# Second attention's output projection: fp32 matmuls replaced by three fp32r products of high and low parts

## Chip, cores and metric

One Trainium2 chip, the kernel on one core. The metric is the device time of the program in microseconds (us), median of three runs.

## The reference, cut to what matters

A block of two layers on `x` (32 sequences of 128 tokens, 128 features) with a context of 32 x 120 tokens: a gated cross attention with 16 heads of 8, a gated ternary feed-forward, a gated cross attention with 16 heads of 64, and a gated mixture of 8 experts. The change touches the second attention:

```python
q = (x @ Wq).reshape(B, N, HEADS, DIM_HEAD)          # HEADS 16, DIM_HEAD 64
k = (context @ Wk).reshape(B, M, HEADS, DIM_HEAD)
v = (context @ Wv).reshape(B, M, HEADS, DIM_HEAD)
attn = jax.nn.softmax(jnp.einsum('bihd,bjhd->bhij', q, k) * SCALE, axis=-1)
out = jnp.einsum('bhij,bjhd->bihd', attn, v).reshape(B, N, INNER)    # INNER 1024
return out @ Wo                                                     # Wo 1024 x 128
# outside: x = x + tanh(g_xattn[1]) * that
```

## The kernel before

It is written engine by engine: each of TensorE, ScalarE, VectorE, GpSimd and the DMA queue of SyncE has one program, with semaphores between them. Four stages follow one another: first attention, feed-forward, second attention, experts. Each stage is a software pipeline over the 32 sequences (over 39 blocks of sorted rows in the experts). The order inside a step is written out by hand in a function of each engine, `attn1(it, turn, slot)` for the second attention; `staged_quads` runs it with four steps unrolled in a loop.

The second attention's step `it` on TensorE (function `attn1`, from L807): scores of sequence `it` (L825, 32 records, banks 0 to 3), which first wait until both halves of `o1T` of sequence `it-2` are out of banks 0 and 1 (the semaphore `oT`); transposes of two quarters of the probabilities of `it-1` (L844); a quarter of the q projections of the next pair; **the output projection of sequence `it-2` (L903)**; the router's small matmuls (L911, or L921 to L925); the other two quarters of the transposes; another q projection; the k projections, of which the first waits for `x` of `it-2` and for VectorE's reading of the router's logits or ranks (`r_lg`, L1549; `r_at`, L1490); the attention times v of `it-1` (L879, 32 records, into banks 0 and 1); two v projections; three transposes for a later sequence.

The q, k and v projections are already made in three products: the helper `three` (L847 to L851) multiplies high by high, high by low and low by high parts of type fp32r, all into one bank. Each product is one record of TensorE with one weight load. The output projection is plain fp32, which TensorE runs as two records for each matmul, so 16 for its eight chunks of 128 rows:

```python
for n in range(C1):
    mm = pe.matmul(bank[7][:, 0:D], o1T[:, n, :], wo1[:, n, :], start=(n == 0), stop=(n == C1 - 1))
mm.then_inc(c["y_pe"], 1)
```

`o1T` comes out of PSUM in two halves of 128x512: ScalarE copies bank 0 after its last `exponent` (L1194) and VectorE bank 1 after `sums(2)` (L1568). On ScalarE two copies of v, the router's and `xcT_hi` (L1211) follow; on VectorE `sums(3)` and the difference `xcT_lo` (L1574), then `xn` (L1293) and the maxima of the next scores. VectorE adds the projection's result to `x` (L1542) behind three `shift`s and `sums(0)`.

At the start `Wo` (512 KB) is loaded by the SyncE queue (L380) and scaled by VectorE (L1397). ScalarE makes the three `w1_hi` (L1045), later copies two ternary matrices (L1047, L1048); VectorE makes the three `w1_lo` (L1416) and then adds a bias row (L1419), which TensorE and GpSimd wait for before the first attention begins.

`k1` (L181) holds two pairs' keys, written by ScalarE (L1156). `b2_bc` (L214) is the experts' second bias, loaded by the SyncE queue ahead of `W1`; `b1` is loaded behind the last transposes of the second attention (L416).

Of the kernel before, what the change touches and what calls it, by code (L numbers as in the profile page):

```python
# [16 lines left out]
F32 = mybir.dt.float32  # L17
# [69 lines left out]
def build(nc, x, ctx_in, bias, mask, g_xattn, g_ffn, Wq0, bq0, Wk0, bk0, Wv0, bv0, Wo0, bo0, w_up, w_down,  # L87
# [23 lines left out]
    with stack:  # L111
# [3 lines left out]
        def sem(name):  # L115
# [31 lines left out]
        wo1 = sb("wo1", [128, C1, D])  # L147
# [32 lines left out]
        k1 = sb("k1", [128, 2, C1, 2, S])  # L180
        o1T = sb("o1T", [128, C1, L])  # L181
# [32 lines left out]
        b2_bc = sb("b2_bc", [128, E, D])  # L214
# [72 lines left out]
            "seen", "token", "held", "count_pe", "count", "tails", "blocks")}  # L287
# [31 lines left out]
            "rden", "normed", "p_pe", "prT", "pv_pe", "oT", "y_pe", "x", "var", "pow", "scale")}  # L319
# [17 lines left out]
        def _(sp):  # L337
# [56 lines left out]
            sp.dma_start(b2_bc[:].rearrange("p e d -> p (e d)"), bcast(b2.rearrange("e d -> (e d)"), 128)).then_inc(late_in, 16)  # L394
# [19 lines left out]

            sp.wait_ge(c["p_pe"], NB * B)
# [38 lines left out]
        def _(pool):  # L454
# [148 lines left out]
            def place_rows(pair, use, pp):  # L603
# [10 lines left out]
                pool.tensor_tensor(held[:], powers[:, 0:1], powers[:, 0:1], ALU.add).then_inc(ro["held"], 1)  # L614
# [47 lines left out]
        def _(pe):  # L662
# [144 lines left out]
            def attn1(it, turn, slot):  # L807
# [87 lines left out]
                if live(old, B):  # L895

                    pe.wait_ge(c["oT"], 2 * old + 2)
                    pe.wait_ge(c["hi"], capped(it + 4, B))
                    pe.wait_ge(c["lo"], capped(it + 4, B))
                    at_least(pe, ro["xT"], old)  # L900
                    at_least(pe, c["x"], old)
                    for n in range(C1):
                        mm = pe.matmul(bank[7][:, 0:D], o1T[:, n, :], wo1[:, n, :], start=(n == 0), stop=(n == C1 - 1))  # L903
                    mm.then_inc(c["y_pe"], 1)
# [77 lines left out]
            pe.wait_ge(wo1_set, 1)  # L982
# [46 lines left out]
        def _(act):  # L1029
# [14 lines left out]
            for n in range(3):  # L1044
                act.copy(w1_hi[n][:], w1_raw[n]).then_inc(w1_hi_set, 1)  # L1045
            act.wait_ge(prep_pe, 2)
# [80 lines left out]
            def attn1(it, turn, slot):  # L1127
# [62 lines left out]
                if live(prv, B):  # L1190

                    act.wait_ge(c["pv_pe"], 2 * prv + 1)
                    at_least(act, c["y_pe"], prv)
                    act.copy(o1T[:, 0:4, :].rearrange("p c l -> p (c l)"), bank[0][:]).then_inc(c["oT"], 1)  # L1194
# [38 lines left out]
        def _(dve):  # L1233
# [183 lines left out]

            dve.wait_ge(prep_pe, 3)
# [89 lines left out]
            def attn1(it, turn, slot):  # L1508
# [55 lines left out]
                if live(prv, B):  # L1564

                    dve.wait_ge(c["pv_pe"], 2 * prv + 2)
                    at_least(dve, c["y_pe"], prv)
                    dve.tensor_copy(o1T[:, 4:8, :].rearrange("p c l -> p (c l)"), bank[1][:]).then_inc(c["oT"], 1)  # L1568
# [92 lines left out]
```

## Time and profile before

| | |
|---|---|
| three runs | 958.29, 957.75, 956.49 us; median 957.75 |
| the profiled execution's own time | 958.29 us |
| its span | 956.5 us |
| mean granted TensorE clock | 0.962 |
| chain that ended last | TensorE 63% of the span, VectorE 17% |
| busy: TensorE matmul, weight load | 849.0 us (89%), 675.6 us (71%) |
| busy: VectorE, ScalarE, GpSimd | 714.1 us (75%), 547.4 us (57%), 487.1 us (51%) |
| second attention | about 402 to 818 us of the span |

PE is TensorE's matmul row and PEld its weight loads, which run beside it. Records of PE overlap, as a matmul's latency is longer than its time in the array: what one costs is the distance of the starts in a dense stretch, not its duration. DVE is VectorE, ACT ScalarE, POOL GpSimd. A number in square brackets behind a row of the timeline is idle time of that engine just before it, and who ended it.

### The profile page before, as it was taken

What the parts mean: (1) busy time and instruction counts of PE and PEld (TensorE: products, weight loads), DVE (VectorE), ACT (ScalarE), POOL (GpSimd) and SP (SyncE); (2) the same over time, 40 slices, a digit from 0 to 9 for tenths busy, and PEclk for the clock granted to TensorE, in tenths of its full rate; (3) what the DMA queues carried; (4) which work ended last, traced back from release to release, by engine and by line L of the source; (5) the groups of instructions that cost most, each with busy time, mean ns of one, the idle gap of its engine ahead of it and who ended that gap; (6) DMA issues with size and microseconds to landing.
All of it is one profiled execution on the core that took longest, in us unless ns stands there. A gap on an engine that the chain in (4) does not pass through costs nothing.

```text
span 956.5 us, 28894 instructions
## 1 busy us (share of the span) xinstructions
PE 849.0 (89%) x8588; PEld 675.6 (71%) x8589; DVE 714.1 (75%) x1906; ACT 547.4 (57%) x1191; POOL 487.1 (51%) x818
## 2 busy tenths in 40 slices
PE   0599999999986997799999999999999997299995
PEld 0276666666664775689988989998989986166663
DVE  3599999999984776398888888888888885244442
ACT  1277777777763554476666667666676764023231
POOL 2377888888873224043445544445455553234443
PEclk9999999999997999799999999999999999599998
DMA  6366566666544000000000000000000002222221
GB/s 181 103 151 153 151 155 156 154 152 160 151 125 117 0 0 0 11 8 6 19 17 19 17 7 12 16 16 16 16 16 14 13 13 100 81 64 68 65 70 25
DMA packets 107044, 62.59 MB, mean 65 GB/s; under 512 B 77529, under 2 KB 102620, under 8 KB 106864
## 3 DMA queue, kind: packets, MB, share of 16 engines
q1 hardware_dynamic: 103488, 55.59, 22.0%
q0 software_dynamic: 2784, 6.33, 1.9%
q8 instruction: 29, 0.48, 0.2%
q14 instruction: 23, 0.19, 0.1%
q10 hardware_dynamic: 720, 0.00, 0.0%
HBM read 54.38 MB, written 7.97 MB: 65 GB/s over the span
## 4 chain that ended last, share of the span: by engine, by line
PE 63%; DVE 17%; issue 10%; POOL 3%; DMA 2%; SPq 2%; ACT 2%; DVEq 1%; POOLq 0%; ACTq 0%
PE bank L879 6%; PE bank L849 5%; PE bank L710 5%; PE bank L825 4%; PE bank L1001 4%; DVE b_t L1333 4%; PE bank L851 4%; PE bank L850 4%; PE bank L1012 3%; PE bank L844 3%; PE bank L699 3%; DVE mx L1517 3%; PE bank L784 3%; PE bank L903 3%; PE bank L793 3%
## 5 line engine op out<-in xcount | busy, mean ns | idle before, releaser
L559 POOL TENSOR_TENSOR b_t<-b_t,rden 128x480 f32<-128x480 f32 x128 | 125.2, 991 | 205.6 <-DVE rden L1310 205.5
L533 POOL TENSOR_TENSOR b_t<-b_t,mx 128x480 f32<-128x480 f32 x128 | 126.2, 986 | 47.1 <-DVE mx L1339 47.1
L1137 ACT COPY prT<-bank 120x512 f32<-120x512 f32 x128 | 68.9, 590 | 100.8 <-PE bank L844 100.8
L1071 ACT ACTIVATE b_t<-b_t 128x480 f32<-128x480 f32 x128 | 78.1, 612 | 58.5 <-POOL b_t L533 58.4
L1333 DVE TENSOR_TENSOR b_t<-bank,w_t 128x480 f32<-128x480 f32 x128 | 83.0, 648 | 15.0 <-PE bank L699 10.0
L1520 DVE TENSOR_TENSOR b_t<-bank,mx 128x480 f32<-128x480 f32 x128 | 84.3, 658 | 12.8
L849 PE MATMUL bank<-xcT_hi,w_hi 128*128 128x256 f32 (+1 forms) x256 | 79.9, 312 | 8.1 <-DVE r_lg L1549 2.8
L1517 DVE TENSOR_REDUCE mx<-bank 128x4 f32<-128x480 f32 x128 | 83.2, 650 | 3.4 <-PE bank L825 3.4
L1339 DVE TENSOR_REDUCE mx<-b_t 128x4 f32<-128x480 f32 x128 | 83.1, 649 | 2.4
L1305 DVE TENSOR_REDUCE den<-b_t 128x4 f32<-128x480 f32 x128 | 81.7, 638 | 0.5 <-ACT b_t L1143 0.5
L1143 ACT ACTIVATE b_t<-b_t 128x480 f32<-128x480 f32 x128 | 77.6, 609 | 1.9 <-DVE b_t L1520 1.5
L710 PEld LDWEIGHTS bank<-ident,b_t 128*120 128x120 f32 x512 | 57.3, 140 | 24.5 <-ACT b_t L1071 23.9
L850 PE MATMUL bank<-xcT_lo,w_hi 128*128 128x256 f32 (+1 forms) x256 | 72.5, 283 | 0.0
L851 PE MATMUL bank<-xcT_hi,w_lo 128*128 128x256 f32 (+1 forms) x256 | 72.4, 283 | 0.0
L844 PE MATMUL bank<-ident,b_t 128*120 128x128 f32 x512 | 69.4, 278 | 2.2 <-POOL b_t L559 2.1
L710 PE MATMUL bank<-ident,b_t 128*120 128x128 f32 x512 | 70.1, 281 | 1.0 <-ACT b_t L1071 0.8
L1065 ACT COPY prT<-bank 120x512 f32<-120x512 f32 x128 | 68.5, 590 | 3.7 <-PE bank L710 3.6
L825 PE MATMUL bank<-k,proj_t 64*128 64x120 f32 x1024 | 65.6, 278 | 1.2 <-DVE o1T L1568 0.8
L879 PE MATMUL bank<-prT,work 120*64 120x128 f32 x1024 | 64.5, 280 | 2.1 <-ACT prT L1137 2.1
L825 PEld LDWEIGHTS bank<-k,proj_t 64*128 64x128 f32 x1024 | 59.7, 188 | 6.9 <-issue 6.9
L1621 DVE TENSOR_TENSOR work<-bank,b_t 128x512 f32<-128x512 f32 x39 | 27.0, 692 | 48.3 <-PE bank L1001 48.3
L903 PE MATMUL bank<-wo,o1T 128*128 128x128 f32 x512 | 62.5, 275 | 0.6 <-DVE o1T L1568 0.6
(232 smaller groups left out, 2167.6 us busy)
## 6 DMA issues: line engine op xcount, KB each, us to landing
w_t<-in_fside_Bx16xSxS SPq DMA_DIRECT2D x128, 240.0 KB, 2.7
ctx_tok<-in_ctx SPq DMA_DIRECT2D x64, 60.0 KB, 1.8
work<-sorted_rows SPq DMA_DIRECT2D x39, 65.0 KB, 1.8
work<-sorted_rows SPq DMA_DIRECT2D x39, 64.0 KB, 1.8
xs<-in_x SPq DMA_DIRECT2D x32, 64.0 KB, 2.3
w_t<-in_L_ffn_W SPq DMA_DIRECT2D x1, 2048.0 KB, 9.0
b_t<-in_L_ffn_b SPq DMA_DIRECT2D x1, 2048.0 KB, 7.5
mask_i<-in_mask_Bx1xSxS_ik SPq DMA_DIRECT2D x32, 60.0 KB, 1.8
```

What stands on the lines that cost most here:

```text
L533: pool.tensor_tensor(s, s, mx[:, par, HB * j:HB * j + HB].unsqueeze(2).to_broadcast([L, HB, S]), ALU.subtract).then_inc(a["shifted"], 1)
L559: pool.tensor_tensor(p, p, rden[:, par, HB * j:HB * j + HB].unsqueeze(2).to_broadcast([L, HB, S]), ALU.mult).then_inc(s["normed"], 1)
L710: mm = pe.transpose(bank[4 + j % 2][0:S, n * L:n * L + L], sc[:, npar, HB * j + n, :], ident[:])
L825: mm = pe.matmul(bank[2 * g + r][:, n * S:n * S + S], q1[rows, here, n_, par, :], k1[rows, here, n_, par, :], start=(n == 0), stop=(n == H ...
L844: mm = pe.transpose(b_[0:S, n * L:n * L + L], sc[:, npar, HB * j + n, :], ident[:])
L849: pe.matmul(b_, hi_l, hi_r, start=first_, stop=False, skip_group_check=True)
L850: pe.matmul(b_, hi_l, lo_r, start=False, stop=False, skip_group_check=True)
L851: return pe.matmul(b_, lo_l, hi_r, start=False, stop=last, skip_group_check=True)
L879: mm = pe.matmul(bank[g][64 * r:64 * r + 64, n * L:n * L + L], v1[:, npar, HD1 * head:HD1 * head + HD1], prT[:, HB * (2 * g + r) + n, :], ...
L903: mm = pe.matmul(bank[7][:, 0:D], o1T[:, n, :], wo1[:, n, :], start=(n == 0), stop=(n == C1 - 1))
L1333: dve.tensor_tensor(s, bank[j][:, 0:HB * S].rearrange("p (h s) -> p h s", h=HB), bias_t[:, par, HB * j:HB * j + HB, :], ALU.add).then_inc( ...
L1517: dve.reduce_max(m, s, AX_X).then_inc(c["max"], 1)
```

## The change

The output projection is made by the helper `three`: three fp32r products for each of the eight chunks, into the same bank. For this `o1T` becomes `o1T_hi` and `o1T_lo`. ScalarE writes both high halves (it reads bank 0, then bank 1, and signals a new semaphore `oh`); VectorE waits for each of them and writes both low halves as the bank minus the high part (signalling `oT`). `Wo` is split once at the start, by a ScalarE copy and a VectorE subtraction. To make room, raw `Wo` and later `b2` are laid into the memory of `k1`; the load of `b2` moves behind the last scores. A semaphore that nobody waited for is dropped.

```diff
--- before.py
+++ after.py
@@ -144,7 +144,6 @@
         w1_raw = [w2_t[:, n * H * HD1:(n + 1) * H * HD1] for n in range(3)]
         w1_hi = [sb(f"w1_hi{n}", [D, H * HD1], F32R) for n in range(3)]
         w1_lo = [sb(f"w1_lo{n}", [D, H * HD1], F32R) for n in range(3)]
-        wo1 = sb("wo1", [128, C1, D])
 
 
         xs = sb("xs", [L, B, D])
@@ -177,8 +176,13 @@
         xcT_hi = sb("xcT_hi", [D, 4, L + S], F32R)
         xcT_lo = sb("xcT_lo", [D, 4, L + S], F32R)
         q1 = proj_t[:].rearrange("p (a c t l) -> p a c t l", a=2, c=C1, t=2)
-        k1 = sb("k1", [128, 2, C1, 2, S])
-        o1T = sb("o1T", [128, C1, L])
+        k1_t = sb("k1_t", [128, 2 * C1 * 2 * S])
+        k1 = k1_t[:].rearrange("p (a c t s) -> p a c t s", a=2, c=C1, t=2)
+        wo1 = k1_t[:, 0:C1 * D].rearrange("p (c d) -> p c d", c=C1)
+        o1T_hi = sb("o1T_hi", [128, C1, L], F32R)
+        o1T_lo = sb("o1T_lo", [128, C1, L], F32R)
+        wo1_hi = sb("wo1_hi", [128, C1, D], F32R)
+        wo1_lo = sb("wo1_lo", [128, C1, D], F32R)
 
 
         b1_t = sb("b1_t", [128, E * M])
@@ -211,7 +215,7 @@
         w_gate_t = sb("w_gate_t", [D, E])
         bg_bc = sb("bg_bc", [128, E])
         b1_bc = b1_t[:].rearrange("p (e m) -> p e m", e=E)
-        b2_bc = sb("b2_bc", [128, E, D])
+        b2_bc = k1_t[:, 0:E * D].rearrange("p (e d) -> p e d", e=E)
         blank = sb("blank", [128, REC])
         before = sb("before", [128, 128])
         before_bf = sb("before_bf", [128, 128], BF16)
@@ -284,7 +288,7 @@
         blanked = sem("blanked")
         ro = {n: sem("r_" + n) for n in (
             "tables", "stats", "rstd", "xn", "xT_pe", "xT", "l_pe", "lg", "pick", "exp", "gate", "ranks_pe", "place",
-            "seen", "token", "held", "count_pe", "count", "tails", "blocks")}
+            "seen", "token", "count_pe", "count", "tails", "blocks")}
         placed = [[sem(f"placed{p}{n}") for n in range(2)] for p in range(2)]
         ex = {n: sem("m_" + n) for n in ("xT_pe", "xT", "up_pe", "hid", "t_pe", "hidT", "y_pe", "y2", "y", "idle")}
         x_in = [sem(f"x_in{n}") for n in range(4)]
@@ -316,7 +320,7 @@
             "var", "pow", "scale")}
         c = {n: sem("c_" + n) for n in (
             "ln", "xcT_pe", "hi", "lo", "q_pe", "q", "k_pe", "k", "v_pe", "v", "s_pe", "max", "shifted", "exp", "den",
-            "rden", "normed", "p_pe", "prT", "pv_pe", "oT", "y_pe", "x", "var", "pow", "scale")}
+            "rden", "normed", "p_pe", "prT", "pv_pe", "oh", "oT", "y_pe", "x", "var", "pow", "scale")}
 
 
         v0_own = [v0[:, p, :].rearrange("s (n g c) -> s n g c", n=HB, g=NB)[:, :, :, 0:HD0] for p in range(2)]
@@ -391,7 +395,6 @@
 
             sp.dma_start(w_gate_t[:], w_gate).then_inc(gate_in, 16)
             sp.dma_start(bg_bc[:], bcast(b_gate, 128)).then_inc(gate_in, 16)
-            sp.dma_start(b2_bc[:].rearrange("p e d -> p (e d)"), bcast(b2.rearrange("e d -> (e d)"), 128)).then_inc(late_in, 16)
             sp.wait_ge(a["biased"], NB * B)
             sp.dma_start(w1_t[:].rearrange("d (e m) -> d e m", e=E), W1.rearrange("e d m -> d e m")).then_inc(late_in, 16)
 
@@ -412,6 +415,8 @@
                 load_ctx(pair * 2, 0)
                 load_ctx(pair * 2 + 1, 1)
 
+            sp.wait_ge(c["s_pe"], NB * B)
+            sp.dma_start(b2_bc[:].rearrange("p e d -> p (e d)"), bcast(b2.rearrange("e d -> (e d)"), 128)).then_inc(late_in, 16)
             sp.wait_ge(c["p_pe"], NB * B)
             sp.dma_start(b1_t[:], bcast(b1.rearrange("e m -> (e m)"), 128)).then_inc(late_in, 16)
 
@@ -611,7 +616,7 @@
                 pool.wait_ge(ro["xn"], pair * 2 + 2)
                 pool.wait_ge(ro["gate"], pair * 3 + 3)
                 pool.wait_ge(ro["place"], pair * 4 + 4)
-                pool.tensor_tensor(held[:], powers[:, 0:1], powers[:, 0:1], ALU.add).then_inc(ro["held"], 1)
+                pool.tensor_tensor(held[:], powers[:, 0:1], powers[:, 0:1], ALU.add)
                 for n in range(2):
                     pool.indirect_dma_start(out=sorted_rows,
                                             out_offset=bass.IndirectOffsetOnAxis(ap=place[:, pp, n:n + 1], axis=0),
@@ -900,7 +905,8 @@
                     at_least(pe, ro["xT"], old)
                     at_least(pe, c["x"], old)
                     for n in range(C1):
-                        mm = pe.matmul(bank[7][:, 0:D], o1T[:, n, :], wo1[:, n, :], start=(n == 0), stop=(n == C1 - 1))
+                        mm = three(bank[7][:, 0:D], o1T_hi[:, n, :], o1T_lo[:, n, :], wo1_hi[:, n, :], wo1_lo[:, n, :],
+                                   first_=(n == 0), last=(n == C1 - 1))
                     mm.then_inc(c["y_pe"], 1)
                 if par == 0 and live(pair, B // 2):
 
@@ -979,7 +985,7 @@
 
             pe.wait_ge(f["x"], B)
             pe.wait_ge(w1_lo_set, 3)
-            pe.wait_ge(wo1_set, 1)
+            pe.wait_ge(wo1_set, 2)
             pe.wait_ge(gate_in, 32)
             pe.wait_ge(before_set, 1)
             staged_quads(pe, B, attn1, ahead=4, behind=5)
@@ -1043,6 +1049,8 @@
             act.wait_ge(wvo1_in, 32)
             for n in range(3):
                 act.copy(w1_hi[n][:], w1_raw[n]).then_inc(w1_hi_set, 1)
+            act.wait_ge(wo1_set, 1)
+            act.copy(wo1_hi[:], wo1[:]).then_inc(w1_hi_set, 1)
             act.wait_ge(prep_pe, 2)
             act.copy(upT, bank[3][:].rearrange("p (c d) -> p c d", c=FC)).then_inc(prep_a, 1)
             act.mul(downT, bank[4][:].rearrange("p (c d) -> p c d", c=FC), tg[:, 2:3]).then_inc(prep_a, 1)
@@ -1189,9 +1197,10 @@
                     exponent(3)
                 if live(prv, B):
 
-                    act.wait_ge(c["pv_pe"], 2 * prv + 1)
-                    at_least(act, c["y_pe"], prv)
-                    act.copy(o1T[:, 0:4, :].rearrange("p c l -> p (c l)"), bank[0][:]).then_inc(c["oT"], 1)
+                    for g in range(2):
+                        act.wait_ge(c["pv_pe"], 2 * prv + g + 1)
+                        at_least(act, c["y_pe"], prv)
+                        act.copy(o1T_hi[:, 4 * g:4 * g + 4, :].rearrange("p c l -> p (c l)"), bank[g][:]).then_inc(c["oh"], 1)
                 if live(it, B):
                     copy_v(0)
                     copy_v(1)
@@ -1415,6 +1424,9 @@
                 dve.wait_ge(w1_hi_set, n + 1)
                 dve.tensor_tensor(w1_lo[n][:], w1_raw[n], w1_hi[n][:].bitcast(F32), ALU.subtract).then_inc(w1_lo_set, 1)
 
+            dve.wait_ge(w1_hi_set, 4)
+            dve.tensor_tensor(wo1_lo[:], wo1[:], wo1_hi[:].bitcast(F32), ALU.subtract).then_inc(wo1_set, 1)
+
             dve.wait_ge(prep_pe, 3)
             dve.tensor_tensor(bo0_bc[:], bank[7][:, 0:D], bo0_bc[:], ALU.add).then_inc(bo_set, 1)
 
@@ -1563,9 +1575,12 @@
                     sums(2)
                 if live(prv, B):
 
-                    dve.wait_ge(c["pv_pe"], 2 * prv + 2)
-                    at_least(dve, c["y_pe"], prv)
-                    dve.tensor_copy(o1T[:, 4:8, :].rearrange("p c l -> p (c l)"), bank[1][:]).then_inc(c["oT"], 1)
+                    for g in range(2):
+                        dve.wait_ge(c["oh"], 2 * prv + g + 1)
+                        at_least(dve, c["y_pe"], prv)
+                        dve.tensor_tensor(o1T_lo[:, 4 * g:4 * g + 4, :].rearrange("p c l -> p (c l)"), bank[g][:],
+                                          o1T_hi[:, 4 * g:4 * g + 4, :].rearrange("p c l -> p (c l)").bitcast(F32),
+                                          ALU.subtract).then_inc(c["oT"], 1)
                 if live(it, B):
                     sums(3)
                 if live(far, B):
```

## Rows read from the trace of the kernel before

**Rows 1.** Stretch 600 to 700 us: busy us of PE, PEld, DVE, ACT, POOL; clock

```profile
600.00:700.00 100.00, 98.78 (x1025) 90.42 (x1023) 85.10 (x241) 68.84 (x146) 48.61 (x86) 1.00 0.04 14
```

**Rows 2.** weight loads by form: count, busy us, mean ns, idle before, releasers

```profile
L903 PEld LDWEIGHTS bank<-wo,o1T 128*128 128x128 f32 x512 | 59.8, 192 | 0.9 <-DVE o1T L1568 0.7 <-issue 0.2
...
L850 PEld LDWEIGHTS bank<-xcT_lo,w_hi 128*128 128x128 f32 x256 | 50.0, 195 | 0.0
...
L722 PEld LDWEIGHTS bank<-prT,work 120*32 120x32 f32 x1024 | 23.7, 110 | 14.6 <-issue 10.0 <-ACT prT L1065 3.1
...
L693 PEld LDWEIGHTS bank<-mask_b,ident_bf 128*128 128x128 bf16 x128 | 11.0, 98 | 30.5 <-DVE b_t L1333 22.0 <-issue 5.7
```

**Rows 3.** timeline of TensorE's matmuls in two steps: start us, us, instruction

```profile
621.74 0.40 PE L850 MATMUL bank<-w_lo,xcT_hi 128*120 128x512 f32 x1
...
622.67 0.40 PE L851 MATMUL bank<-w_hi,xcT_lo 128*120 128x512 f32 x1
...
626.94 1.95 PE L903 MATMUL bank<-wo,o1T 128*128 128x128 f32 x16
628.72 0.51 PE L911 MATMUL bank<-w_gate_t,r_rowT 128*128 128x8 f32 x4
...
630.70 0.27 PE L849 MATMUL bank<-xcT_hi,w_hi 128*128 128x240 f32 x1
...
631.93 0.27 PE L851 MATMUL bank<-xcT_hi,w_lo 128*128 128x240 f32 x1
```

**Rows 4.** timeline of weight loads at 628 us

```profile
628.61 0.53 PEld L911 LDWEIGHTS bank<-w_gate_t,r_rowT 128*128 128x128 f32 x4
```

**Rows 5.** timeline, starts of the scores of single steps

```profile
507.82 2.05 PE L825 MATMUL bank<-k,proj_t 64*128 64x120 f32 x32
...
623.32 2.05 PE L825 MATMUL bank<-k,proj_t 64*128 64x120 f32 x32
...
635.93 2.05 PE L825 MATMUL bank<-k,proj_t 64*128 64x120 f32 x32
...
648.75 2.05 PE L825 MATMUL bank<-k,proj_t 64*128 64x120 f32 x32
...
661.82 2.05 PE L825 MATMUL bank<-k,proj_t 64*128 64x120 f32 x32
...
751.38 2.05 PE L825 MATMUL bank<-k,proj_t 64*128 64x120 f32 x32
...
787.28 2.05 PE L825 MATMUL bank<-k,proj_t 64*128 64x120 f32 x32 [0.85 <-DVE o1T L1568]
```

**Rows 6.** timeline, first k projections that waited for VectorE, and VectorE adding to x

```profile
502.48 0.38 PE L849 MATMUL bank<-xcT_hi,w_hi 128*128 128x240 f32 x1 [2.06 <-DVE r_lg L1549]
...
655.72 0.29 DVE L1542 TENSOR_TENSOR stage<-bank,xs 128x128 f32<-128x128 f32 x1 [0.23 <-issue]
...
656.47 0.38 PE L849 MATMUL bank<-xcT_hi,w_hi 128*128 128x240 f32 x1 [0.17 <-DVE r_lg L1549]
```

**Rows 7.** timelines of TensorE, ScalarE and VectorE around the eviction of banks 0 and 1

```profile
632.13 1.97 PE L879 MATMUL bank<-prT,work 120*64 120x128 f32 x32
...
633.97 0.61 ACT L1194 COPY o1T<-bank 128x512 f32<-128x512 f32 x1
...
634.54 0.69 DVE L1568 COPY o1T<-bank 128x512 f32<-128x512 f32 x1
...
636.87 0.42 DVE L1574 TENSOR_TENSOR xcT_lo<-bank,xcT_hi 128x248 fp32r<-128x248 f32 x1 [0.86 <-ACT xcT_hi L1211]
```

**Rows 8.** timelines of VectorE and ScalarE at the start

```profile
27.73 3.49 DVE L1416 TENSOR_TENSOR w_lo<-w_t,w_hi 128x1024 fp32r<-128x1024 f32 x3
31.93 0.29 DVE L1419 TENSOR_TENSOR bo_bc<-bank,bo_bc 128x128 f32<-128x128 f32 x1 [0.71 <-PE bank L678]
...
29.87 0.58 ACT L1047 COPY ffn_t<-bank 128x512 f32<-128x512 f32 x1 [6.97 <-PE bank L674]
```

**Rows 9.** timeline of VectorE as the second attention runs out

```profile
802.06 0.29 DVE L1542 TENSOR_TENSOR stage<-bank,xs 128x128 f32<-128x128 f32 x1 [3.03 <-DMA sorted_rows<-stage,place]
```

## The prediction

> **What bounds the kernel now.** Read the chain that ended last first, which is for the most part TensorE's (the table above), then the busy time of a steady stretch [rows 1]: between 600 and 700 us TensorE is busy 98.8 of 100 us at a granted clock of 1.00, its full 2.4 GHz. VectorE is busy 85 and ScalarE 69. A busy PE row is not yet a full array, so look at the starts. The scores of one step to the next start 12.61, 12.82 and 13.07 us apart [rows 5]; from 507.82 to 751.38 us there are 19 steps, 12.82 us in the mean. The steps longer than 12.61 are those in which the first k projection waited for VectorE [rows 6] (one of 14 such in these 19 steps). So 12.61 us is TensorE's own work in a step, 0.21 us a step are waits for VectorE, 4.0 us in the 19 together, and one step as the loop begins waited 2.06 us [rows 6]. What is added to TensorE ahead of that wait first fills these holes, and then lengthens the step one for one.
>
> **TensorE: records.** Before, a projection has 16 records, started from 626.94 to 628.72: 1.78 us, 111 ns each [rows 3]. Afterwards it has 8 x 3 = 24, since a product of fp32r is one record: the q and k projections make 256 of each of the three products' weight loads in 32 sequences, 8 per sequence [rows 2]. Whether 24 records cost more than 16 hangs on one number, the distance of an fp32r record with 128 columns to the next. No row shows it. Two things can set it.
>
> The moving side: six fp32r records with 512 columns stand 232 ns apart (four distances from 621.74 to 622.67), those with 240 columns 112 ns (eleven from 630.70 to 631.93) [rows 3]. That is 0.44 ns a column, and 63 ns at 128 columns.
>
> The weight side: every record loads its own 128 columns. Loads of fp32r with 128 columns take 195 ns, of fp32 192 ns, of fp32 with 32 columns 110 ns [rows 2]: 0.85 ns a column, or 109 ns for the loading itself. The router's matmul shows what that does when little moves: four fp32 records of 8 columns each have their four loads in 0.53 us, so the starts lie (0.53 - 0.19) / 3 = 113 ns apart [rows 4], no closer than those with 128 columns. I take 112 ns for the new record, as the fp32r load is as long as the fp32 one; the 240-column row says that it can't be more by much. The ends are 63 ns (the load hidden altogether) and 120 ns. At 112 ns the projection takes 24 x 0.112 = 2.69 us, 0.91 us more. High by high and high by low share their stationary side, but the projections that share it today load it each time.
>
> The Trainium skill, "TensorE: Matmul & The Clock Gate", section "LDWEIGHTS (loading the stationary operand)", gives the columns divided by 1.2 as the nanoseconds of a load. By that rule, 107 ns, the added time would be an estimated 0.79 us a sequence, and the trace's slope agrees with it.
>
> **What of it reaches the end.** Of 32 projections, 28 lie in steps that are full on TensorE: 28 x 0.91 = 25.5 us. The holes take back 4.0 us, and 0.9 us in the step that waited 2.06: the projection stands ahead of the k projection, and VectorE's part of that wait doesn't move, since it adds the result to `x` late today: at 655.72 us [rows 6], where TensorE was through with it at about 654.3 (scores at 648.75, and the projection ends 5.57 us behind them, as 626.94 + 1.95 stands to 623.32 [rows 3, 5]). It has it 1.4 us before it uses it. The last four steps have no q and k projections; there TensorE waits already (0.85 us for `o1T` at 787.28 [rows 5]), and the next-to-last `x` waits 3.03 us for a scatter [rows 9], which hides 0.91 us whole. The very last projection is on the path with 0.91 us and a longer hand-over of 0.6 us. For the two before I take 0.6 us each. Together 2.7 us, between 0 and 5.
>
> **ScalarE and VectorE in the loop.** ScalarE's second high half costs one more copy of 0.61 us, of which about 0.5 add to its queue; VectorE now makes two differences of about 0.69 instead of one copy of 0.69 us [rows 7], that is 0.6 to 0.7 us more. ScalarE is idle in 31 of 100 us [rows 1], about 4 us a step. VectorE idles 0.86 us ahead of `xcT_lo` [rows 7], waiting for work at the end of TensorE's step, and that cover grows with the step. Now the added wait: behind it on VectorE stand `sums(3)` and `xcT_lo`, and TensorE's next scores wait for `oT`. Today the attention times v ends at about 634.1, ScalarE's copy starts at 633.97 and VectorE's at 634.54, and the scores start at 635.93 [rows 5, 7]. With the change ScalarE writes its halves from 633.97 to 635.1, VectorE its own from 634.6 to 635.9. That would just touch the scores, but these come up to 0.91 us later than today. So I cost it at nothing in the full steps; without that cover it would be the 0.6 us that I charge as the pipeline runs out.
>
> **Start.** ScalarE's copy of `Wo` (128x1024, by size two of its 0.61 us copies) stands in the 6.97 us in which it waits before L1047: nothing. VectorE's subtraction is one more of the three that take 3.49 us together, 1.16 us, right ahead of the bias row which waited 0.71 us [rows 8]: 0.45 us, and everything starts behind that row. Bounds 0 and 1.2.
>
> **DMAs.** `b2` (512 KB) is loaded at the last scores, long before the first expert; `W1` is free to go earlier. The SyncE queue has nothing else behind it but `b1`, due later. GpSimd's dropped signal: nothing.
>
> **Sum:** 25.5 - 4.0 - 0.9 + 2.7 + 0.45 = 23.7 us on the profiled execution's own 958.29 us, 982.0 us. That execution lies 0.5 us above the median of the three runs, so I predict 981.5 us, 2.5% slower. About 0.2%, 1.9 us, is what a measurement can tell from no change.
>
> **Rivals.**
> *The load is hidden (0.07).* If an fp32r load of 128 columns takes less of the array than its row says, the moving side alone decides: 24 x 63 = 1.51 us, 0.27 less than now. The steps that wait for VectorE win nothing; the other 13 or so win 3.4 us, and start and end give back 1.1: 955.5 us, faster. It decides below 1.78 / 24 = 74 ns. For it: fp32r needs one record where fp32 needs two, and the load of bf16 takes 98 ns [rows 2]. Against it: the fp32r load doesn't, it takes 195 ns. In the Trainium skill the section "Weight-path perf modes" of the TensorE page has a fast load for 128 weights of a type that isn't FP32; fp32r's row speaks against that.
> *In between (0.03).* At 81 ns, 24 records cost 1.94 us, 0.16 more; the holes take most of it: about 962 us. The Trainium skill, same page, section "Back-to-back issue gap", gives 81 ns for a stream of loads and matmuls with 128 columns; the two fp32 rows at 111 and 113 ns speak for more here.
> *The hand-over becomes the bound (0.08).* Bank to high part to low part to scores is a chain over two engines with a queue on each. If VectorE gets to it only after `sums(2)` and the second difference ends 0.6 us behind the scores' turn, each full step has 0.6 us more: about 998 us. Against it: 0.9 us of cover.
> *Few columns are slow (0.03).* An fp32r record of 128 columns might take as long as both records of an fp32 matmul, as no row has fewer than 240. That would be 24 x 2 x 111 ns, 5.3 us, 3.5 more: 1070 to 1095 us. This also stands for the change not doing what it says.
>
> **How the numbers follow.** The forecast has 0.79. Its own range: at 107 ns instead of 112 the sum falls by 28 x 0.12 = 3.4 us, at 120 it rises by 5.4; holes that stay add up to 4.9, start and end 3 either way. That is 974 to 992. It leaves out the four rivals with 0.21, so I reach down a little, to 972. Faster has 0.05 and the same 0.02 (both from the first rival, whose value sits at the bound), slower 0.93.
>
> **What would show it.** L851 and its two neighbours should show 768 records more with 128x128, their starts 107 to 113 ns apart, weight loads of about 195 ns; starts near 60 ns prove the first rival. The waits of L849 for `r_lg` and `r_at` should vanish and full steps start 13.5 us apart. `o1T_lo` should end before TensorE wants the scores; if L825 waits for it, the hand-over is the bound. The bias row should move from 31.93 to 32.4 us. The prediction is wrong if the steps stay near 12.8 us, or grow beyond 14.

## The result, and the profile after

The changed kernel takes 989.82 us (median of four runs, 986.90 to 991.87) against 957.83 us for the kernel before (four runs, 956.49 to 958.29): a ratio of 1.0334, 95% interval 1.0301 to 1.0367, so 32 us slower. That lies inside the range, near its upper end. The profiled execution took 986.9 us, with a span of 985.0 and a mean granted clock of 0.961.

**The records.** These are the groups of the costliest instructions on the page of the changed kernel that belong to the projection: line, engine, operation, count, busy us, mean ns, and idle time ahead of it with its releaser.

```profile
L856 PE MATMUL bank<-wo_hi,o1T_lo 128*128 128x128 f32 x256 | 70.9, 277 | 0.0
L855 PE MATMUL bank<-wo_lo,o1T_hi 128*128 128x128 f32 x256 | 70.8, 276 | 0.0
L854 PE MATMUL bank<-wo_hi,o1T_hi 128*128 128x128 f32 x256 | 69.5, 272 | 1.2 <-DVE o1T_lo L1581 1.2
```

There are 768 records where there were 512. A mean of 276 ns says nothing of the cost, because matmuls overlap; the starts do. The timeline of TensorE in one step of the changed kernel (start us, us, instruction):

```profile
631.31 0.22 PE L854 MATMUL bank<-wo_hi,o1T_hi 128*128 128x128 f32 x1
631.37 0.28 PE L855 MATMUL bank<-wo_lo,o1T_hi 128*128 128x128 f32 x1
631.48 0.27 PE L856 MATMUL bank<-wo_hi,o1T_lo 128*128 128x128 f32 x1
...
633.82 0.28 PE L856 MATMUL bank<-wo_hi,o1T_lo 128*128 128x128 f32 x1
633.94 0.18 PE L927 MATMUL bank<-onehot,before_bf 128*128 128x16 bf16 x1
```

24 records from 631.31 to 633.94 are 2.63 us, and 22 distances from 631.37 to 633.82 give 111 ns a record. Before, 16 records took 1.78 us [rows 3]. So a projection costs 0.85 us more. The weight loads are as long as those of the other fp32r products [rows 2]; this is the group of the middle product in the view of weight loads by form:

```profile
L855 PEld LDWEIGHTS bank<-wo_lo,o1T_hi 128*128 128x128 f32 x256 | 49.5, 193 | 0.0
```

**The steps.** Starts of the scores (line 830 now) in the timeline of the changed kernel:

```profile
512.96 2.05 PE L830 MATMUL bank<-k_t,proj_t 64*128 64x120 f32 x32 [0.17 <-DVE o1T_lo L1581]
...
627.68 2.05 PE L830 MATMUL bank<-k_t,proj_t 64*128 64x120 f32 x32
...
640.99 2.05 PE L830 MATMUL bank<-k_t,proj_t 64*128 64x120 f32 x32
```

From 627.68 to 802.37 us lie 13 steps of 13.21 to 13.63 us, 13.44 in the mean, where the kernel before had 12.82 [rows 5]. But four steps earlier on are much longer: those that begin at 470.22, 498.08, 553.10 and 610.44 take 14.65, 14.88, 17.19 and 17.24 us, 10.2 us more together than four of 13.44. The kernel before had one such step, the 14.95 us that end at 507.82. No term of the prediction stands for these.

**Where a long step comes from.** VectorE's timeline in the step that begins at 553.10, beside a step without delay, and GpSimd's rows of the same time:

```profile
554.79 2.82 DVE L1302 TENSOR_SCALAR xn<-xs,mean_all,scale_all 128x128 f32 x1 [0.43 <-issue]
...
642.07 0.34 DVE L1302 TENSOR_SCALAR xn<-xs,mean_all,scale_all 128x128 f32 x1
```

```profile
554.59 0.98 POOL L621 DMA_INDIRECT sorted_rows<-stage,place  x1 [0.30 <-issue]
555.56 1.96 POOL L564 TENSOR_TENSOR b_t<-b_t,rden 128x480 f32<-128x480 f32 x2
```

The normalisation `xn` takes 0.34 us alone. In many other steps of the changed kernel it takes 0.59 to 0.74, until one scaling of GpSimd's is over, and those steps are no longer for it. Here it takes 2.82 and ends at 557.61, 0.09 us behind GpSimd's unbroken chain of a scatter's descriptors and two scalings of the probabilities (554.59 to 557.52). The other three long steps begin with an `xn` of 2.73, 2.21 and 2.82 us, and the one long step before with this `xn`, against this chain of GpSimd (VectorE's and GpSimd's timelines of the kernel before):

```profile
494.21 2.52 DVE L1293 TENSOR_SCALAR xn<-xs,mean_all,scale_all 128x128 f32 x1
...
494.70 1.94 POOL L559 TENSOR_TENSOR b_t<-b_t,rden 128x480 f32<-128x480 f32 x2
```

VectorE's whole queue moves back by about 2.5 us. Behind it TensorE waits for `r_lg` ahead of a k projection, and in this step it then runs at a lower clock. From the timeline of the changed kernel:

```profile
563.35 0.38 PE L854 MATMUL bank<-xcT_hi,w_hi 128*128 128x240 f32 x1 [1.79 <-DVE r_lg L1561]
...
565.41 3.05 PE L884 MATMUL bank<-prT,work 120*64 120x128 f32 x32
```

And busy time by stretch (PE, PEld, DVE, ACT, POOL, then the granted clock):

```profile
562.00:566.00 4.00, 2.65 (x18) 2.44 (x20) 3.19 (x16) 2.04 (x6) 2.07 (x5) 0.78 0.00 0
566.00:570.00 4.00, 4.00 (x38) 3.49 (x35) 3.00 (x7) 2.72 (x6) 1.93 (x2) 0.79 0.00 0
```

The clock is 1.00 in the stretches ahead (558 to 562 us) and behind (570 to 574); means of 0.78 and 0.79 say that part of these 8 us ran at 1.2 instead of 2.4 GHz. The same stands at 622 to 626 us, with 0.57, behind another wait of 1.79 us. The attention times v, 1.97 us in a full step [rows 7], takes 3.05. The wait of 1.79 us and the fall of the clock together make the step 17.19 us instead of 13.44, 3.75 more. Run 3 below has the two apart.

### The profile page after: what moved, and what is told of

It is laid out like the page before. It is cut to its first block, busy times and chain, and to the rows that moved or that the text cites. A ratio compares the mean times of both kernels' runs of the same rounds, so it can differ in the third digit from the quotient of the medians.

```text
span 985.0 us, 29544 instructions
## 1 busy us (share of the span) xinstructions
PE 878.2 (89%) x8844; PEld 705.8 (72%) x8845; DVE 745.8 (76%) x1939; ACT 563.5 (57%) x1224; POOL 487.5 (49%) x818
## 4 chain that ended last, share of the span: by engine, by line
PE 69%; DVE 13%; issue 8%; POOL 3%; ACT 2%; SPq 2%; DMA 1%; DVEq 1%; POOLq 0%; ACTq 0%
PE bank L854 7%; PE bank L856 6%; PE bank L855 6%; PE bank L830 5%; PE bank L884 5%; PE bank L849 5%; PE bank L715 5%; PE bank L1007 4%; DVE b_t L1342 4%; PE bank L1018 3%; PE bank L704 3%; PE bank L789 3%; PE bank L798 2%; PE bank L698 2%; PE bank L727 2%
## 5 line engine op out<-in xcount | busy, mean ns | idle before, releaser
L1532 DVE TENSOR_TENSOR b_t<-bank,mx 128x480 f32<-128x480 f32 x128 | 84.2, 658 | 12.8
L856 PE MATMUL bank<-wo_hi,o1T_lo 128*128 128x128 f32 x256 | 70.9, 277 | 0.0
L855 PE MATMUL bank<-wo_lo,o1T_hi 128*128 128x128 f32 x256 | 70.8, 276 | 0.0
L854 PE MATMUL bank<-wo_hi,o1T_hi 128*128 128x128 f32 x256 | 69.5, 272 | 1.2 <-DVE o1T_lo L1581 1.2
L830 PE MATMUL bank<-k_t,proj_t 64*128 64x120 f32 x1024 | 65.6, 277 | 3.0 <-DVE o1T_lo L1581 2.1
```

Of the source, the lines that this page charges most:

```text
L830: mm = pe.matmul(bank[2 * g + r][:, n * S:n * S + S], q1[rows, here, n_, par, :], k1[rows, here, n_, par, :], start=(n == 0), stop=(n == H ...
L854: pe.matmul(b_, hi_l, hi_r, start=first_, stop=False, skip_group_check=True)
L855: pe.matmul(b_, hi_l, lo_r, start=False, stop=False, skip_group_check=True)
L856: return pe.matmul(b_, lo_l, hi_r, start=False, stop=last, skip_group_check=True)
L1532: dve.tensor_tensor(sc[:, par, HB * j:HB * j + HB, :], s, m.unsqueeze(2).to_broadcast([L, HB, S]), ALU.subtract).then_inc(c["shifted"], 1)
```

## The experiments

Two theories for the 10 us beyond the projections: `xn` meets a chain of GpSimd's (then moving either apart removes the long steps), or the clock and VectorE's fuller queue make them (then they stay). And for the projections: the weight load sets the distance of 111 ns, or the moving side does.

**1. `xn` later, in the changed kernel and in the one before.** VectorE normalises the next images' rows behind its three subtractions of the maximum instead of ahead of them; the same edit in both.

```diff
-                if live(far, B):
-                    normalise_all(far, par, c, "xcT_pe")
                 if live(it, B):
                     shift(0)
                     shift(1)
                     shift(2)
+                if live(far, B):
+                    normalise_all(far, par, c, "xcT_pe")
+                if live(it, B):
                     sums(0)
```

> The changed kernel with one instruction of VectorE moved: xn stands behind the third shift, not ahead of the first. Theory of the collision: in the changed kernel four xn took 2.2 to 2.8 us instead of 0.34, each until GpSimd was through with a scatter and two scalings, and cost about 10 us of steps between them; where xn stands now GpSimd is idle, so all should take 0.3 to 0.4 us, no step should exceed 13.7 us, and the time falls by 7 to 10 us to 980 to 983, near the forecast. Rival, the hand-over through ScalarE and VectorE is what costs more than forecast: xn doesn't matter to it, the time stays within 2 us of 990.

> The same move of xn in the kernel before. Collision: it had one long xn (2.52 us) that cost 2.1 us, so 2 us less at most, 955 to 957. If xn's work on VectorE is merely shifted, the k projection's waits for VectorE (0.21 us a step) stay and nothing else changes. Rival: the move delays the transposes of xn, 1 us or more slower.

The changed kernel with it takes 977.53 us (975.22 to 979.38), ratio 1.0200 (1.0184 to 1.0215) to the kernel before: 12.3 us below the changed kernel, more than the 7 to 10 expected. Its profiled execution (span 977.5) has no `xn` above 0.40 us, no fall of the clock before the last scores, and 24 steps from 470.50 to 793.07 that lie between 13.20 and 13.63. The rows answering to those at 554.79, from VectorE's timeline:

```profile
556.48 0.34 DVE L1302 TENSOR_SCALAR xn<-xs,mean_all,scale_all 128x128 f32 x1
```

GpSimd's two scalings stand at 553.57 to 555.51 there, ahead of it. The kernel before with the same edit takes 955.19 us (954.08 to 955.76), ratio 0.9975 (0.9965 to 0.9984): its one long step is gone too. So the collisions, with the two falls of the clock that went with them, account for 12.3 us after and 2.4 us before, 9.9 of the 32 us. The change without them costs 977.5 - 955.2 = 22.3 us; the forecast was 23.7.

**2. GpSimd's chain moved instead.** The changed kernel, `xn` in its old place, GpSimd's counting and scatter ahead of its second scaling rather than behind it.

```diff
-                if live(it, B):
-                    scale_probs(it, par, 1, c)
                 if par == 1 and live(pair, B // 2):
                     count_rows(pair, slot // 2)
                     place_rows(pair, turn - 1, slot // 2)
                 if live(it, B):
+                    scale_probs(it, par, 1, c)
                     scale_probs(it, par, 2, c)
```

> The changed kernel (xn where it was), with one thing moved on GpSimd: counting and scattering the rows stands ahead of the second scaling of a step, not behind it. Theory, VectorE's xn can't run while GpSimd has a chain of work without a gap: the scatter now ends earlier, and three scalings of 1 us follow it about when xn starts; an xn that starts inside this chain ends when the chain ends, up to 3 us; one that starts in a gap takes 0.34. In which steps it meets the chain will change, and each long xn must end within 0.1 us of the end of a GpSimd instruction. Rival, the long xn comes from the scatter's own transfer or from VectorE's code: they stay in the steps at 471, 499, 555 and 612 us and fit no end on GpSimd.

978.64 us (976.61 to 979.31), ratio 1.0231 (1.0214 to 1.0249): 11.2 us below the changed kernel. The `xn` rows follow GpSimd's. VectorE's and GpSimd's timelines of this kernel:

```profile
632.64 1.48 DVE L1301 TENSOR_SCALAR xn<-xs,mean_all,scale_all 128x128 f32 x1
...
646.40 0.65 DVE L1301 TENSOR_SCALAR xn<-xs,mean_all,scale_all 128x128 f32 x1
```

```profile
631.14 2.90 POOL L564 TENSOR_TENSOR b_t<-b_t,rden 128x480 f32<-128x480 f32 x3
...
645.98 0.99 POOL L564 TENSOR_TENSOR b_t<-b_t,rden 128x480 f32<-128x480 f32 x1 [0.88 <-DVE rden L1318]
```

Twice `xn` ends 0.08 us behind GpSimd's scalings, at 634.12 against 634.04 and at 647.05 against 646.97. An `xn` of up to 1.5 us still happens, in every fourth step, but costs little: the steps lie between 13.2 and 13.95 us, 13.51 in the mean, 0.07 more than with `xn` later. The rival, that VectorE is simply full, falls with these two: its work is the same in all three kernels.

**3. Fewer moving columns, fewer stationary columns.** Both from the changed kernel as it is. The first computes the two products with a low part for 64 of the 128 output columns only (the correction of the others is left out), which halves the moving side of 16 of the 24 records; the second computes them for 64 of the 128 tokens only, which halves their weight loads.

```diff
+                        h_ = slice(0, D // 2)
+                        pe.matmul(bank[7][:, 0:D], o1T_hi[:, n, :], wo1_hi[:, n, :], ...)
+                        pe.matmul(bank[7][:, h_], o1T_hi[:, n, :], wo1_lo[:, n, h_], ...)
+                        mm = pe.matmul(bank[7][:, h_], o1T_lo[:, n, :], wo1_hi[:, n, h_], ...)
```

```diff
+                        h_ = slice(0, L // 2)
+                        pe.matmul(bank[7][:, 0:D], o1T_hi[:, n, :], wo1_hi[:, n, :], ...)
+                        pe.matmul(bank[7][h_, 0:D], o1T_hi[:, n, h_], wo1_lo[:, n, :], ...)
+                        mm = pe.matmul(bank[7][h_, 0:D], o1T_lo[:, n, h_], wo1_hi[:, n, :], ...)
```

> The changed kernel, but the products with a low part are made for the first 64 output columns only (the others lack this correction): 16 of the 24 records have 64 moving columns, the loads stay at 128. If the weight load sets the distance, it stays at 111 ns and a projection at 2.63 us. If the moving side sets any of it, the 16 records come closer, and a projection takes 2.0 us or less.

> The changed kernel, but the products with a low part are made for the first 64 tokens only (the others lack this correction): 16 of 24 records load 64 columns and move 128. If the load sets the distance, these come to about 63 ns (the moving side) and a projection takes some 8 x 111 + 16 x 65 = 1.9 us. If something else costs 111 ns a record, it stays at 2.6 us.

TensorE's timeline with fewer moving columns:

```profile
639.49 0.30 PE L909 MATMUL bank<-wo_hi,o1T_hi 128*128 128x128 f32 x1
639.63 0.25 PE L910 MATMUL bank<-wo_lo,o1T_hi 128*128 128x64 f32 x1
639.71 0.28 PE L911 MATMUL bank<-wo_hi,o1T_lo 128*128 128x64 f32 x1
639.82 0.31 PE L909 MATMUL bank<-wo_hi,o1T_hi 128*128 128x128 f32 x1
```

and with fewer stationary columns:

```profile
629.91 0.28 PE L909 MATMUL bank<-wo_hi,o1T_hi 128*128 128x128 f32 x1
630.02 0.22 PE L910 MATMUL bank<-wo_lo,o1T_hi 128*64 128x128 f32 x1
630.09 0.23 PE L911 MATMUL bank<-wo_hi,o1T_lo 128*64 128x128 f32 x1
630.15 0.27 PE L909 MATMUL bank<-wo_hi,o1T_hi 128*128 128x128 f32 x1
```

A triple takes 0.33 us in the first (639.49 to 639.82), as in the changed kernel, though two of its three records move half as much; it takes 0.24 us in the second (629.91 to 630.15), where the narrow records stand 0.06 to 0.07 apart. A projection takes 2.60 us in the first and 1.82 in the second, where it took 2.63. The times follow: 985.15 us (one run; full steps 13.17 to 13.63, and five long ones of 14.64 to 15.82, 8.7 us more together than five of the others) and 967.07 us (one run; full steps 12.80 to 13.36, and one long one of 15.22). The load of the stationary side sets the distance.

The five long steps of the first also separate what the changed kernel has together. Three are collisions again, with an `xn` of 2.73, 2.22 and 2.82 us. Two others, of 15.10 and 15.11 us, have an `xn` of 0.34 or 0.35 and no wait of TensorE, but a lower clock for part of 4 us. From the timelines of VectorE and TensorE, and the view of busy time by stretch (columns as above):

```profile
608.21 2.82 DVE L1304 TENSOR_SCALAR xn<-xs,mean_all,scale_all 128x128 f32 x1 [0.43 <-issue]
...
616.76 0.38 PE L854 MATMUL bank<-xcT_hi,w_hi 128*128 128x240 f32 x1 [1.78 <-DVE r_lg L1563]
...
636.70 0.34 DVE L1304 TENSOR_SCALAR xn<-xs,mean_all,scale_all 128x128 f32 x1
```

```profile
618.00:622.00 4.00, 4.00 (x45) 3.31 (x43) 3.83 (x9) 3.51 (x8) 1.97 (x4) 1.00 0.00 0
...
642.00:646.00 4.00, 4.00 (x24) 4.00 (x24) 2.80 (x14) 2.52 (x5) 1.91 (x5) 0.59 0.00 0
```

The first collision of 2.82 us makes a step of 15.82 at full clock, 2.2 us more than the 13.63 of the same step with `xn` later. The changed kernel's two, of the same length and with the clock's fall, take 17.19 and 17.24, so the fall is worth 1.4 us there. By itself it is worth 1.5 (15.10 for 13.62).

**4. The number of products.** All with `xn` later, so beside 977.53 us. First two of the three products (high by low of `Wo` left out, 16 records), then four (low by low added, 32 records), then one (high by high alone, 8 records; evictions and splits are kept).

```diff
-                        mm = three(bank[7][:, 0:D], o1T_hi[:, n, :], o1T_lo[:, n, :], wo1_hi[:, n, :], wo1_lo[:, n, :], ...)
+                        pe.matmul(bank[7][:, 0:D], o1T_hi[:, n, :], wo1_hi[:, n, :], ...)
+                        mm = pe.matmul(bank[7][:, 0:D], o1T_lo[:, n, :], wo1_hi[:, n, :], ...)
```

```diff
+                        three(..., first_=(n == 0), last=False)
+                        mm = pe.matmul(bank[7][:, 0:D], o1T_lo[:, n, :], wo1_lo[:, n, :], ...)
```

```diff
+                        mm = pe.matmul(bank[7][:, 0:D], o1T_hi[:, n, :], wo1_hi[:, n, :], ...)
```

> The changed kernel with xn later (977.5 us) and without the product of the high part by the low part of Wo, which the output lacks: 16 records in a projection, as before, all evictions as changed. If the records are the cost, a projection takes 1.78 us and the time falls by 0.85 us x 28 less the holes that VectorE opens again (0.36 a step), to 956 to 960. Rival, the added copy and difference and their hand-over cost as much: 970 or more remains.

> The changed kernel with xn later and the low by low product as a fourth: 32 records. No holes are left to fill, so each projection adds 8 x 111 ns = 0.89 us one for one, in 30 of 32 steps: 977.5 + 27 = 1003 to 1006 us, steps of 14.3 us in the mean. Rival: if TensorE had slack left, less than 20 us.

> The changed kernel with xn later and the high by high product alone: 8 records in a projection, both corrections left out. TensorE has 0.9 us less a step than with two products. If VectorE's chain to the first k projection and the hand-over set the step where TensorE doesn't, little of it comes: 12.3 to 12.7 us a step, 945 to 957. If TensorE alone set the step with two products, all of it comes: 11.9 us a step and 932.

| records | time, us (range) | ratio to before (95%) | full steps, us |
|---|---|---|---|
| 32 | 1004.42 (1002.49 to 1004.65) | 1.0493 (1.0475 to 1.0511) | 14.08 to 14.53 |
| 24 | 977.53 (975.22 to 979.38) | 1.0200 (1.0184 to 1.0215) | 13.20 to 13.63 |
| 16 | 957.83 (955.97 to 959.14) | 1.0001 (0.9992 to 1.0011) | 12.72 to 12.74, each fourth 13.07 |
| 8 | 954.35 (953.34 to 956.23) | 0.9978 (0.9967 to 0.9989) | 12.69 to 12.73, each fourth 13.07 |

Eight records are 8 x 111 ns = 0.89 us a projection, 28.4 us in 32. From 24 to 32 they cost 26.9 us, nearly one for one. From 16 to 24 they cost 19.7: the holes take a part. From 8 to 16 they cost 3.5, or 2.4 beside the kernel before as it was measured along with each (957.84 and 956.73): nothing in a full step. There TensorE waits for VectorE, as the waits of the kernel with one product show (engine and line, what it waited for, us in total, times, longest):

```profile
PE bank L854 <- DVE r_at L1501: 13.0, 13, 1.0
PE bank L854 <- DVE r_lg L1561: 7.7, 13, 0.8
```

So about 12.7 to 12.8 us a step is a floor that work delivered by VectorE sets in the kernels with the new evictions. The kernel before, at 12.82, has one copy in place of two differences on VectorE; no run shows its own floor.

**5. The rest of the change without its matmuls.** `xn` later, all evictions and splits as changed, but the projection is one fp32 product of the two high parts (those with a low part left out).

```diff
+                        mm = pe.matmul(bank[7][:, 0:D], o1T_hi[:, n, :].bitcast(F32), wo1_hi[:, n, :].bitcast(F32), ...)
```

> The changed kernel with xn later, but the projection is plain fp32 of the high parts alone (16 records; the low parts are made and not used, and the output lacks them). It has all of the change but its matmuls. If those are the cost: within 1.5 us of two_products, 956 to 960, that is 1 to 4 us above the kernel before with xn later (955.2), for the start and the hand-over. Rival as there: 970 or more.

It takes 957.99 us (956.41 to 959.42), ratio 1.0005 (0.9993 to 1.0016), 2.8 us above the kernel before with `xn` later. The matmuls make 977.5 - 958.0 = 19.5 of the 22.3 us.

**6. The matmuls without the new eviction.** `xn` later, 24 records, but ScalarE rounds bank 0 and VectorE bank 1 as before, and no low part of `o1T` is made; the third product takes the high part and `Wo`'s low part again in its place. The lines are set beside those of the kernel before.

```diff
-                    act.copy(o1T[:, 0:4, :]..., bank[0][:]).then_inc(c["oT"], 1)
+                    act.copy(o1T_hi[:, 0:4, :]..., bank[0][:]).then_inc(c["oT"], 1)
...
-                    dve.tensor_copy(o1T[:, 4:8, :]..., bank[1][:]).then_inc(c["oT"], 1)
+                    dve.tensor_copy(o1T_hi[:, 4:8, :]..., bank[1][:]).then_inc(c["oT"], 1)
```

> The changed kernel with xn later, all 24 records and 24 loads, but banks 0 and 1 evicted as before: ScalarE copies one, VectorE the other, and the third product reads a high part and the low part of Wo in place of the low part of o1T, so the output is off by that. The hand-over was seen to hold up the scores by about 0.1 us in half of the steps, 0.6 to 0.9 us each as the stage ends: 973 to 976 against 977.5. Rival, the hand-over is the greater part of the change: below 968.

It takes 972.44 us (970.42 to 972.92), ratio 1.0153 (1.0131 to 1.0174): 5.1 us below 977.53, 0.6 us beyond what my theory expected. The two profiled executions differ by more, 7.4 us in their spans. Full steps are 13.36 us in the mean, 0.08 less, which is some 2 us; 4.0 us lie behind the last scores, where the profiled execution needs 168.3 us instead of 172.3. How much of that is the hand-over and how much differs from run to run was not told apart. These 5.1 and the 2.8 us of the run before don't add to one number either: a delay that TensorE's holes absorb with 16 records counts in full with 24.

## Why the prediction was right or wrong

**The record's distance: right, 111 ns for 112.** The argument from the weight side held, and run 3 shows it as a cause: half of the moving columns changed a projection by 0.03 us, half of the stationary ones took 0.8 us off each projection. The Trainium skill, "TensorE: Matmul & The Clock Gate", section "LDWEIGHTS (loading the stationary operand)", would make it 107 ns, as it counts the columns loaded. That these set it agrees with run 3, and the measured 111 ns decide. With 24 records the projection costs 0.85 us more, not 0.91, because its first record starts only 0.06 us ahead of the second. The rivals at 74 and 81 ns and the doubled record fell with that.

**What of it reaches the end: right in kind, the sum close by terms that missed both ways.** With no collisions on either side, the profiled executions differ by 23.7 us. Of it 3.5 lie in the first four steps (51.21 against 47.71 us from the second attention's second scores; 0.88 a step, where TensorE had no holes), 16.0 in the next 23 (308.95 against 292.99; 0.69 a step), 3.2 in the last three and 0.5 behind the last scores (172.3 against 171.8, the prediction's "last four" of 2.7, measured 3.7), and about 0.6 ahead of them all. The holes' term, 0.21 us a step, was somewhat small: 0.85 of added work and 0.08 of hand-over gave 0.69 a step here, so the holes took 0.24, and 0.31 if the changed kernel's 13.44 is set against the 12.82 of the kernel before. That the sum comes out at the forecast's 23.7 is luck: 19.5 us in the loop for 20.6 (25.5 less 4.0 and 0.9), 3.7 at its end for 2.7, 0.6 ahead of it for 0.45.

The term for the holes was too small because 12.61 us is not TensorE's own work in every step. It is that of a step with the router's four fp32 records, which take 0.37 us from the first to what follows. Every other step has three small bf16 records in their place. In TensorE's timeline of the kernel before:

```profile
769.19 0.17 PE L921 MATMUL bank<-onehot,before_bf 128*128 128x16 bf16 x1
...
769.27 1.07 PE L844 MATMUL bank<-ident,b_t 128*120 128x128 f32 x8
```

They take 0.08 us, 0.29 less. So a step of 12.82 with them holds a hole of 12.82 - 12.61 + 0.29 = 0.5 us, where the prediction has 0.21. With the change, the steps with the fp32 records take 13.62 and the others 13.21 to 13.31.

**Hand-over: the forecast's nothing was wrong by a little.** `o1T_lo` did not end before TensorE wanted the scores in every step; the scores start about 0.1 us later in half of the steps, and ScalarE's two halves, one behind the other, hold up VectorE's. In its timeline:

```profile
639.56 1.29 DVE L1581 TENSOR_TENSOR o1T_lo<-bank,o1T_hi 128x512 fp32r<-128x512 f32 x2 [0.54 <-ACT o1T_hi L1203]
```

It ends at 640.85, 0.14 us ahead of the scores at 640.99. I had put 0.9 us of cover there; run 6 says that the pair of evictions costs up to 5.1 us. The rival with 0.6 us a step did not come about: it is 0.08.

**Start: 0.34 for 0.45.** The subtraction stands where it was expected, ahead of the bias row, in VectorE's timeline of the changed kernel:

```profile
30.70 1.22 DVE L1428 TENSOR_TENSOR wo_lo<-k_t,wo_hi 128x1024 fp32r<-128x1024 f32 x1
31.83 0.28 DVE L1431 TENSOR_TENSOR bo_bc<-bank,bo_bc 128x128 f32<-128x128 f32 x1
```

From the first `w_lo` at 27.29 to the bias row it is 4.54 us, where it was 4.20 [rows 8].

**The step that failed: "one step as the loop begins waited 2.06 us".** I took this wait [rows 6] as a single event of the loop's start, let the added work fill 0.9 us of it, and never asked what made VectorE late. The rows above answer it: an `xn` that a chain of GpSimd's work held for 2.52 us. With the change four steps meet such a chain instead of one, two of them with a fall of the clock, which run 3 prices at 1.4 us each. That is, within 0.2 us, the 9.9 us by which the result exceeds 957.8 + 22.3, and why 989.8 lies near the upper end of a range that was made wide for other reasons.

What decides whether they meet is where two queues stand to each other, to some hundredths of a us. GpSimd has two scatter rows in every other step, the second followed by two scalings without a gap. From the timelines of GpSimd and VectorE in a step of the changed kernel where `xn` kept its length:

```profile
669.32 0.97 POOL L621 DMA_INDIRECT sorted_rows<-stage,place  x1 [0.31 <-issue]
...
669.50 0.34 DVE L1302 TENSOR_SCALAR xn<-xs,mean_all,scale_all 128x128 f32 x1 [0.42 <-issue]
```

Here `xn` starts 0.18 us behind the second scatter row and takes 0.34. In the steps that begin at 553.10 and 610.44 it starts 0.20 us behind it (554.79 against 554.59) and takes 2.82. The traces of the two kernels and of both in run 3 have 22 `xn` that start inside such a second row: the 13 that start 0.04 to 0.19 us behind its start take 0.34 or 0.35 us, the nine that start 0.20 to 0.81 us behind take 2.2 to 2.8. In the kernel before the later ones start 0.04 to 0.08 us behind; with the change they start 0.18 to 0.20, on the edge. So the change moved the two queues by some 0.1 us against each other, to where an `xn` can fall on either side. This is read from the traces; no run moved `xn` by so little. With fewer moving columns (run 3) the step that begins at 552.84 escapes, with 0.19. The size in the other executions stays open: against the profiled one, the fastest of its four, the long steps explain 10.2 us less the 2.1 of before, and the medians ask for 9.9; the executions at 991.5 and 991.9 us, with a mean clock of 0.959 and 0.956 against 0.961, may hold more long steps or more falls of the clock, and no trace of them shows which.

**The signs named in advance.** 768 records, distances of 107 to 113 ns and loads of about 195 ns came as written, and the full steps at 13.44 us for 13.5. The waits for `r_lg` and `r_at` vanished in the full steps; four are left, 5.3 us, one in each long step (0.90, 0.84, 1.79 and 1.79 us). The bias row stands at 31.83, not 32.4, because that execution started its splits 0.4 us earlier.

**The better version.** None of the runs makes three products pay. The fastest complete kernel is the one before with `xn` later, 955.19 us, ratio 0.9975 (0.9965 to 0.9984).

## What to carry to other kernels

Count fp32r products by their weight loads: at 128 moving columns three records of 111 ns took the place of two of 111 ns, half of the moving columns did not bring them closer, and two products only tie with plain fp32 (957.83 and 957.99 us with all else alike). Ahead of adding work to a full engine, explain every odd long step of the profile before, since a collision that happens once can happen four times when queues shift against each other, here by 0.1 us. An engine made lighter pays only down to the next floor: here 0.89 us a step taken off TensorE gave nothing in full steps that already stood at 12.7 to 12.8 us.

## What the hardware showed that I had not expected

**An element-wise operation of VectorE can wait through a whole chain of GpSimd's.** A 0.34 us `xn`, fp32 from on-chip memory to on-chip memory, took 0.65, 1.48, 2.21, 2.52, 2.73 and 2.82 us, and ended 0.08 to 0.10 us behind the last of one, two or three GpSimd instructions that followed one another without a gap. Other operations of VectorE's beside the same scalings kept their length: with `xn` later, the maxima (0.65 us) and subtractions (0.66) that read PSUM ran beside the scalings of 553.57 to 555.51 as fast as elsewhere. The Trainium skill, "SBUF — State Buffer", section "Who interferes with whom", says that a scalar operation of this kind can use the ports that VectorE shares with GpSimd, and that whichever comes second is blocked until the first is over. The trace agrees with the blocking; in its rows the wait lasts to the end of the chain, not of the one instruction that had started first. And an `xn` that starts up to 0.19 us behind a scatter row of 0.97 us runs beside it unhindered (669.50), while from 0.20 us on it waits.

**The granted clock fell amid full work, behind a wait and without one.** Behind TensorE's waits of 1.79 us in the changed kernel it fell twice, for part of the next 8 us. Behind waits of 1.78 us (616.76, run 3, fewer moving columns), 1.99 us (503.30, run 3, fewer stationary columns) and 2.06 us (502.48, the kernel before [rows 6]) it stayed at 1.00. And it fell twice with no wait ahead, at 642 and 724 us of the kernel with fewer moving columns, each time behind a thinned projection and the router's four records of 8 columns; about a dozen other steps of that kernel have the same rows and no fall. A fall cost 1.4 to 1.5 us. So that the wait brings the fall on is not shown, nor what does.
